# Rounding the last pair of groups on GpSimd and a share of the scaling on ScalarE

## The diff under test

The order of the groups in the last stage becomes 0, 1, 6, 2, 3, 7, 4, 5 for products, copies and stores. GpSimd does the addition and the subtraction of groups 6 and 7, one group at a time, from values that ScalarE has scaled; VectorE still makes their `coarse`, between its own sum and difference of pair 0. For groups 2 and 3 ScalarE makes the scaled magnitude straight from `yT` and the scaled values, and VectorE does two instructions in place of three. The magnitude of group 5 is taken earlier by ScalarE, and those of groups 2 and 3 apart from the above are dropped.

```diff
+        ROUNDED = (0, 1, 6, 2, 3, 7, 4, 5)
...
-            for n in range(G):
-                pe.wait_ge(yq_ready, n // 2 + 1 if n < 4 else n - 1)
-                if n < G - 1:
+            VECTOR_DONE = {0: 1, 1: 1, 2: 2, 3: 2, 4: 3, 5: 4}
+
+            for i, n in enumerate(ROUNDED):
+                if n // 2 == PAIRS - 1:
+                    pe.wait_ge(pool_yq, n % 2 + 1)
+                else:
+                    pe.wait_ge(yq_ready, VECTOR_DONE[n])
+                if i < G - 1:
...
-            for n in range(G - 3, G - 1):
-                magnitudes(Group(0, n))
+            magnitudes(Group(0, G - 2))
+            magnitudes(Group(0, G - 1))
+
+            def scaled_values(q, lo, hi):
+
+                return run(scaled[q][:, lo:hi], yT[:, q * 2 * T + lo:q * 2 * T + hi], ACT.Copy, scale=xmag[:, 2:3])
+
+            act.wait_ge(yT_ready, G)
+            act.wait_ge(scales_ready, 1)
+            scaled_values(PAIRS - 1, 0, T).then_inc(pool_scaled, 1)
+            run(coarse[1][:, :], yT[:, 2 * T:4 * T], ACT.Abs, scale=xmag[:, 7:8]).then_inc(split_coarse, 1)
+            scaled_values(1, 0, 2 * T).then_inc(scaled_ready, 1)
             act.wait_ge(gain_out, 1)
             act.wait_ge(wq_ready, 1)
             run(wout[:, :], wq[:, :], ACT.Copy, scale=xmag[:, 4:5]).then_inc(wout_ready, 1)
-            magnitudes(Group(0, G - 1))
-            for n in range(G):
...
+            scaled_values(PAIRS - 1, T, 2 * T).then_inc(pool_scaled, 1)
+            for i, n in enumerate(ROUNDED):
...
+            q = PAIRS - 1
+            pool.wait_ge(coarse_ready, 2)
+            for half, (lo, hi) in enumerate(((0, T), (T, 2 * T))):
+                pool.wait_ge(pool_scaled, half + 1)
+                nc.gpsimd.tensor_tensor(summed[q][:, lo:hi], scaled[q][:, lo:hi], coarse[q][:, lo:hi],
+                                        ALU.add).then_inc(pool_sum, 1)
+                pool.wait_ge(pool_sum, half + 1)
+                nc.gpsimd.tensor_tensor(yq[q][:, lo:hi], summed[q][:, lo:hi], coarse[q][:, lo:hi],
+                                        ALU.subtract).then_inc(pool_yq, 1)
...
-            sums(0, 0, 2 * T)
+            sums(0, 0, 2 * T, 1)
             v.tensor_scalar(xmag[:, 4:5], xmag[:, 1:2], 1.0 / FP8_MAX, wmag[:, 3:4], ALU.mult, ALU.mult).then_inc(gain_out, 1)
+            coarser(PAIRS - 1)
             differences(0, 0, 2 * T, 1)
-            for q in range(1, PAIRS - 1):
-                coarser(q)
-                sums(q, 0, 2 * T)
-                if q < PAIRS - 2:
-                    differences(q, 0, 2 * T, q + 1)
-                else:
-                    differences(q, 0, T, q + 1)
-                    differences(q, T, 2 * T, q + 1)
-            coarser(PAIRS - 1)
-            sums(PAIRS - 1, 0, T)
-            differences(PAIRS - 1, 0, T, PAIRS)
-            sums(PAIRS - 1, T, 2 * T)
-            differences(PAIRS - 1, T, T + 256, PAIRS + 1)
-            differences(PAIRS - 1, T + 256, 2 * T, PAIRS + 1)
+            least = ROUNDER * LEAST_EXPONENT
+            dve.wait_ge(split_coarse, 1)
+            dve.wait_ge(scaled_ready, 1)
+            v.scalar_tensor_tensor(summed[1][:, :], coarse[1][:, :], least, scaled[1][:, :],
+                                   ALU.max, ALU.subtract).then_inc(sum_done, 1)
+            dve.wait_ge(sum_done, 2)
+            v.scalar_tensor_tensor(yq[1][:, :], coarse[1][:, :], least, summed[1][:, :],
+                                   ALU.max, ALU.subtract).then_inc(yq_ready, 1)
+            coarser(2)
+            sums(2, 0, T, 3)
+            differences(2, 0, T, 3)
+            sums(2, T, 2 * T, 3)
+            differences(2, T, T + 256, 4)
+            differences(2, T + 256, 2 * T, 4)
```

More of the change, by code:

```diff
@@ L134, in build @@
         summed = [sb(f"summed{q}", [128, 2 * T]) for q in range(PAIRS)]
+        scaled = [sb(f"scaled{q}", [128, 2 * T]) for q in range(PAIRS)]
         yq = [sb(f"yq{q}", [128, 2 * T]) for q in range(PAIRS)]
@@ L176, in build @@
             "xmax_part", "xmax_all", "shift_ready", "gain_out", "scales_ready")
+        pool_scaled, pool_sum, pool_yq, split_coarse, scaled_ready = sems(
+            "pool_scaled", "pool_sum", "pool_yq", "split_coarse", "scaled_ready")
         yabs_ready, coarse_ready, sum_done, yq_ready = sems("yabs_ready", "coarse_ready", "sum_done", "yq_ready")
@@ L283, in _ @@
             steps(sp, step)
-            for n in range(G - 1):
-                sp.wait_ge(out_ready, n + 1)
+            for i, n in enumerate(ROUNDED[:-1]):
+                sp.wait_ge(out_ready, i + 1)
                 store_tiles(sp, n)
@@ L290, in _ @@
                     store_ends(sp, 0, 4)
-                if n == 5:
-                    store_ends(sp, 4, 6)
+                if n == 7:
+                    store_ends(sp, 6, 8)
             sp.wait_ge(last_ready, 1)
-            store_ends(sp, 6, 8)
+            store_ends(sp, 4, 6)
             sp.wait_ge(out_done, 16 * (G + 3))
@@ L511, in _ @@
                     pe.wait_ge(out_ready, 1)
[L512 to L516, removed]
+                    mm(ffn_ps[0][:, 0:D], ident, h2[:, (ROUNDED[-1] * NT + 2) * D:(ROUNDED[-1] + 1) * NT * D], start=True, stop=False)
+            product(n, 0, ffn_ps[n], 0, False)
+            product(n, 1, ffn_ps[n], D, True).then_inc(ffn_ready, 1)
+            pe.wait_ge(yq_ready, 5)
+            product(n, 2, ffn_ps[0], 0, True).then_inc(ffn_ready, 1)
         @block.scalar
@@ L615, in step @@
                              bias=col[:, C_BU0 + c:C_BU0 + c + 1])
-                if k.n < G - 1:
+                if k.n in (2, 3, 6):
                     magnitudes(k + -2)
@@ L621, in step @@
                 if k.last():
+                    magnitudes(k + -2)
                     wait(act, offset2_ready, g.n + 1)
@@ L649, in _ @@
             run(wout[:, :], wq[:, :], ACT.Copy, scale=xmag[:, 4:5]).then_inc(wout_ready, 1)
-            magnitudes(Group(0, G - 1))
-            for n in range(G):
-                act.wait_ge(ffn_ready, n + 1)
-                width = NT * D if n < G - 1 else (NT - 1) * D
+            scaled_values(PAIRS - 1, T, 2 * T).then_inc(pool_scaled, 1)
+            for i, n in enumerate(ROUNDED):
+                act.wait_ge(ffn_ready, i + 1)
+                width = NT * D if i < G - 1 else (NT - 1) * D
                 run(h2[:, n * NT * D:n * NT * D + width], ffn_ps[n][:, 0:width], ACT.Copy).then_inc(out_ready, 1)
             act.wait_ge(out_ready, G)
-            store_tiles(act, G - 1)
+            store_tiles(act, ROUNDED[-1])
         @block.gpsimd
@@ L1000, in coarser, with sums @@
             def coarser(q):
-                dve.wait_ge(yabs_ready, 2 * q + 2)
+                dve.wait_ge(yabs_ready, {0: 2, 2: 4, 3: 6}[q])
                 v.tensor_scalar(coarse[q][:, :], yabs[:, q * 2 * T:(q + 1) * 2 * T], xmag[:, 7:8],
                                 ROUNDER * LEAST_EXPONENT, ALU.mult, ALU.max).then_inc(coarse_ready, 1)
-            def sums(q, lo, hi):
-                dve.wait_ge(coarse_ready, q + 1)
+            def sums(q, lo, hi, made):
+                dve.wait_ge(coarse_ready, made)
                 dve.wait_ge(yT_ready, 2 * q + 2)
@@ L1019, in _ @@
             dve.wait_ge(scales_ready, 1)
-            sums(0, 0, 2 * T)
+            sums(0, 0, 2 * T, 1)
             v.tensor_scalar(xmag[:, 4:5], xmag[:, 1:2], 1.0 / FP8_MAX, wmag[:, 3:4], ALU.mult, ALU.mult).then_inc(gain_out, 1)
+            coarser(PAIRS - 1)
             differences(0, 0, 2 * T, 1)
-            for q in range(1, PAIRS - 1):
-                coarser(q)
-                sums(q, 0, 2 * T)
-                if q < PAIRS - 2:
-                    differences(q, 0, 2 * T, q + 1)
-                else:
-                    differences(q, 0, T, q + 1)
-                    differences(q, T, 2 * T, q + 1)
-            coarser(PAIRS - 1)
-            sums(PAIRS - 1, 0, T)
-            differences(PAIRS - 1, 0, T, PAIRS)
-            sums(PAIRS - 1, T, 2 * T)
-            differences(PAIRS - 1, T, T + 256, PAIRS + 1)
-            differences(PAIRS - 1, T + 256, 2 * T, PAIRS + 1)
+            least = ROUNDER * LEAST_EXPONENT
[12 more added lines that the diff above has]
+            differences(2, T + 256, 2 * T, 4)
             dve.wait_ge(ffn_ready, G + 1)
-            v.tensor_copy(h2[:, (G * NT - 1) * D:G * NT * D], ffn_ps[0][:, 0:D]).then_inc(last_ready, 1)
+            v.tensor_copy(h2[:, (ROUNDED[-1] * NT + 2) * D:(ROUNDED[-1] + 1) * NT * D], ffn_ps[0][:, 0:D]).then_inc(last_ready, 1)
 def shape_constants():
```

## What the kernel has to compute

```python
h = tok(x, W, b)                                # patches @ W + b
h = h + attn(layernorm(h), ...)                 # gated attention, 32 sequences of 92 tokens
h = h + ffn(layernorm(h), weight)

def ffn(x, weight):                             # FP8_MAX = 448
    x_scale = FP8_MAX / max(abs(x))             # one maximum over ALL tokens
    x_fp8 = clip(x * x_scale).astype(float8_e4m3fn)
    w_scale = FP8_MAX / max(abs(weight))
    w_fp8 = clip(weight.T * w_scale).astype(float8_e4m3fn)
    return (x_fp8 @ w_fp8.T) * (1 / x_scale / w_scale)
```

## The kernel as it stood

| | before |
|---|---|
| median of 3 runs | 103.49 us (103.48 to 103.56) |
| profiled execution, its time | 103.62 us |
| its span in the trace | 101.7 us |
| granted TensorE clock | 1.0 throughout |
| busy: TensorE / VectorE / ScalarE / GpSimd | 91% / 80% / 63% / 44% |
| last maximum of all tokens known to ScalarE and VectorE (scale ready) | 87.96 us |
| last VectorE copy of a product ends | 98.89 us |

### Its profile

One profiled execution on the slowest core, in us unless ns is written; L12 is line 12 of the kernel. 1 busy time (PEld: TensorE's weight loads), 2 busy tenths in 40 slices (PEclk: granted clock), 3 DMA queues, 4 the chain that ended last, 5 costly groups with the idle time before them and its releaser, 6 DMA issues.

```text
span 101.7 us, 2055 instructions
## 1 busy us (share of the span) xinstructions
PE 92.7 (91%) x674; PEld 82.1 (81%) x674; DVE 81.7 (80%) x298; ACT 64.2 (63%) x149; POOL 44.8 (44%) x58
## 2 busy tenths in 40 slices
PE   5986997999999999999999999999999999947870
PEld 2562696999999999999999999999899965546650
DVE  4579468669789969988996999499994999799950
ACT  3504689694884977597398769968827334535540
POOL 1075537436169439926943992880725033000000
PEclk9999999999999999999999999999999999999999
DMA  2950023050050014005002100300000000003484
GB/s 58 322 154 0 0 54 94 10 148 0 0 126 22 0 47 111 0 0 142 12 3 47 27 0 0 74 6 0 3 0 0 6 0 3 0 0 102 127 229 134
DMA packets 6492, 5.25 MB, mean 52 GB/s; under 512 B 849, under 2 KB 6353, under 8 KB 6482
## 3 DMA queue, kind: packets, MB, share of 16 engines
q1 hardware_dynamic: 6064, 4.93, 18.2%
q10 hardware_dynamic: 418, 0.20, 0.7%
HBM read 2.30 MB, written 1.51 MB: 37 GB/s over the span
## 4 chain that ended last, share of the span: by engine, by line
PE 73%; DVE 14%; issue 3%; ACT 3%; DMA 3%; DVEq 0%
PE bank L446 14%; PE bank L472 11%; PE bank L309 8%; PE bank L311 8%; PE bank L310 7%; PE bank L396 6%; PE bank L341 5%; PE bank L414 4%; DVE summed L1009 4%; DMA wtok<-tok_w 3%; PE bank L431 2%; PE bank L361 2%; PE bank L501 2%; DVE coarse L1003 2%; PE bank L401 1%
## 5 line engine op out<-in xcount | busy, mean ns | idle before, releaser
L446 PE MATMUL bank<-kern,vv 92*128 92x92 f32 x128 | 15.6, 275 | 0.0
L674 POOL TENSOR_TENSOR pcos<-base,con 128x368 f32<-128x368 f32 x8 | 7.8, 975 | 17.5 <-ACT base L532 17.5
L446 PEld LDWEIGHTS bank<-kern,vv 92*128 92x128 f32 x128 | 14.9, 192 | 0.4 <-issue 0.2
L532 ACT ACTIVATE uT<-bank,col 128x368 f32<-128x368 f32 x16 | 8.2, 565 | 8.4 <-PE bank L311 8.4
L692 POOL TENSOR_TENSOR rr<-powin,expo 128x3 f32<-128x3 f32 x8 | 7.2, 902 | 11.4 <-DVE powin L843 11.3
L472 PE MATMUL bank<-wo,prod 128*128 128x128 f32 x96 | 12.0, 275 | 0.0
L472 PEld LDWEIGHTS bank<-wo,prod 128*128 128x128 f32 x96 | 11.8, 191 | 0.0
L588 ACT ACTIVATE xn<-bank,nmrx,rxg 128x128 f32<-128x128 f32 x24 | 9.3, 460 | 3.7 <-DVE nmrx L887 3.7
L699 POOL TENSOR_SCALAR yn<-h,rr,nmr 128x128 f32<-128x128 f32 x18 | 9.3, 528 | 1.1 <-DVE nmr L848 0.6
L798 DVE SCALAR_TENSOR_TENSOR prod<-bank,uT 128x368 f32<-128x368 f32 x16 | 8.4, 532 | 1.7 <-PE bank L446 1.6
L712 POOL TENSOR_TENSOR rr<-powin,expo 128x6 f32<-128x6 f32 x7 | 9.2, 1318 | 1.2 <-DVE powin L911 1.2
(11 more groups left out here) (116 smaller groups left out, 232.7 us busy)
## 6 DMA issues: line engine op xcount, KB each, us to landing
xT<-patches SPq DMA_DIRECT2D x8, 184.0 KB, 2.6
bswp<-base SPq DMA_DIRECT2D x14, 92.0 KB, 2.1
out<-h SPq DMA_DIRECT2D x7, 128.0 KB, 1.9
wuv<-uv_t SPq DMA_DIRECT2D x1, 320.0 KB, 3.1
out<-h SPq DMA_DIRECT2D x1, 224.0 KB, 2.6
out<-h SPq DMA_DIRECT2D x2, 112.0 KB, 2.3
con<-consts SPq DMA_DIRECT2D x1, 156.0 KB, 3.6
wo<-o_t SPq DMA_DIRECT2D x1, 128.0 KB, 3.1
```

Of the source, the lines that this page charges most:

```text
L446: last = mm(per_batch(kv_ps[c], b), vv[g.par][:, b, c * 128:(c + 1) * 128], per_batch(kern[g.par], b), start=True, stop=True)
L532: run(to, src, ACT.Silu, **kw).then_inc(silu_done, 1)
```

## Forecast, written ahead of the run

VectorE was taken to bound the last stage before the change, TensorE after it. The sum was 103.49 - 1.15 (earlier last copy) + 0.05 (stores), 102.4 us, 8 times in 10 between 101.9 and 102.95 us.

## On the chip

The kernel now needs 0.77% more time.

The changed kernel takes 104.49 us (median of 7 runs, 103.99 to 104.68) against 103.53 us of the kernel before (7 runs, 103.48 to 104.11): a ratio of 1.0077, 95% interval 1.0054 to 1.0099. It is slower. The forecast was 102.4 us. The profiled execution took 104.68 us with a span of 102.9 us, against 103.62 and 101.7 before; it is the slowest of the seven, and the median run has a span of 102.7 us, so differences read from this trace are up to 0.2 us larger than between the medians.

A forecast was written before the change was run, and what follows sets the result against it.

The forecast's parts named there:

- VectorE bounds the last stage: In the kernel before, TensorE's 48 product records run from 90.54 to about 98.57 us, waiting 4.3 us for VectorE's roundings.
- four instructions of 0.99 us: Last stage: GpSimd starts at 89.95 us and needs four instructions of some 0.99 us, giving group 7 at 94.0.
- TensorE then is the bound: Last stage after the change: every source is there in time, so TensorE's 48 records of 0.12 us set the pace.
- the last copy starts 1.15 us earlier: End of the last stage: the last copy starts at 97.45 instead of 98.60 us.
- crowded stores: Main queue: 4.8 us of packets fit between 92.4 us and the end; may cost 0.1 us, 0.05 in the sum.
- instead of 92.0: Last stage: GpSimd has group 6 ready at 92.0 us, before TensorE asks for it at 92.4.
- strongest rival: Last stage: GpSimd and VectorE delay each other in memory, 2 us per GpSimd instruction, end at 104.9 us; slower: chance 0.06.
- ask for group 6 at 92.4 and pair 1 at 93.1: Last stage: TensorE asks for group 6 at 92.4 us (ready 92.0) and pair 1 at 93.1 (ready 92.8).
- The last pair on VectorE: Last stage: the change takes the last pair, about 3.6 us, off VectorE.
- The 4.3 us of waiting for VectorE: Last stage of the kernel before: TensorE and its weight loads wait 4.3 us for VectorE's roundings.
- The first product was forecast at 90.95 us: Start of the last stage's products: first `yq` at about 90.80 instead of 90.40 us, first product at about 90.95.
- some 0.7 for the residual tile, the starts and the step to the copy: TensorE's last stage: beyond 48 x 0.12, adds 0.15, 0.25 for the residual tile and small group starts; copy at 97.45 us.

## Review

### Why the prediction was wrong

The forecast was 102.4 us, 1.1 us faster, by this chain: VectorE bounds the last stage; GpSimd takes one pair off it, with four instructions of 0.99 us, early enough that TensorE never waits; TensorE then is the bound, the last copy starts 1.15 us earlier, and crowded stores cost 0.05 us. Measured were 104.49 us after 103.53 before, slower by 0.77% (interval 0.54 to 0.99%).

**The main cause: GpSimd and VectorE, whose instructions overlap in this stage with their inputs in the on-chip memory (SBUF), hold each other up, so GpSimd finishes group 6 at 93.85 us instead of 92.0, and TensorE stands still for 1.43 us in front of it.** The step that failed is "GpSimd needs four instructions of some 0.99 us". Next to VectorE they took 2.33, 1.44, 0.98 and 1.06 us, 5.8 in place of 4.0. With the two engines made to work one at a time, each took 0.88 us, and VectorE's instructions fell from 1.49 to 0.93 and from 1.02 to 0.41 us. With GpSimd's part left out (zeros for its two groups), and all else of the change in place, the kernel took 102.67 us. The trace reads as turns: the first sum begins at 90.01, while VectorE runs two instructions with two inputs in SBUF until 91.60, and ends 0.74 us after them; VectorE's next, begun at 91.63, lasts 0.56 us longer than alone, and so on in turn. That they take turns at a shared read port is an inference from these overlaps; the slowing in company, and its absence alone, were measured. The Trainium skill, SBUF — State Buffer, "Who interferes with whom", says that a VectorE instruction with two SBUF inputs contends with a GpSimd instruction that reads SBUF, and that of two contending instructions the one that comes second is blocked rather than slowed. The trace agrees that they contend, with 2.33 against 0.88 us, but not in every case on who waits: a VectorE instruction that began at 90.68, 0.67 us after the GpSimd sum, was not held and took 0.92 us, though the sum had begun first. The `coarse`, with one tensor input in bf16, was held up as well (1.02 against 0.41 us); the same section counts the two-port modes of VectorE among those that contend, and which mode ran is not shown by a trace.

**Why the evidence for 0.99 us did not hold.** The prediction had seen this danger as its strongest rival and put it aside, because in the long part of the kernel GpSimd needed 0.99 us while VectorE was busy too. But a mean over GpSimd's own instructions says nothing of what overlapped with what, nor of what the other engine paid. What VectorE ran beside these GpSimd sums of 128x368 was mostly reading a PSUM bank (such as the gate, 0.53 us, with `bank` among its inputs). Where an instruction with both inputs in SBUF did start under such a sum, the kernel before already shows the cost. Its timeline, at two places of the long part:

```profile
39.12 0.99 POOL L683 TENSOR_TENSOR psin<-bswp,con 128x368 f32<-128x368 f32 x1
39.43 0.70 DVE L848 SCALAR_TENSOR_TENSOR nmr<-mv,rr 128x3 f32<-128x3 f32 x1
...
72.12 0.98 POOL L683 TENSOR_TENSOR psin<-bswp,con 128x368 f32<-128x368 f32 x1
72.20 1.30 DVE L806 SCALAR_TENSOR_TENSOR qT<-pcos,col,tq 128x368 f32<-128x368 f32 x1
```

A VectorE instruction on three columns takes 0.70 us and ends at 40.13, as the GpSimd one ends at 40.11; free of it the same line takes 0.15 us. One on 128x368 takes 1.30 us at 72.20, where the median of that line is 0.59. GpSimd held, VectorE waited: so GpSimd's time looked clean, and the price stood in a row of the other engine.

Two SBUF inputs are not enough for it in every case. Beside GpSimd's power on six columns, also with its inputs in SBUF, the kernel before has VectorE instructions of that kind at their usual time, and the power at its usual 1.32 us:

```profile
41.80 1.32 POOL L712 TENSOR_TENSOR rr<-powin,expo 128x6 f32<-128x6 f32 x1
...
42.32 0.58 DVE L814 SCALAR_TENSOR_TENSOR qT<-psin,col,qT 128x368 f32<-128x368 f32 x1
```

So VectorE does not pay for the whole time of whatever GpSimd runs: a long computation on few columns left it free. The other order was not free: a power on three columns that began at 64.07, 0.07 us after such a VectorE instruction, took 1.25 us in place of its median of 0.85. No run tells where the border lies.

The prediction's price for the rival that came true was also reckoned wrong. It took 2 us for each instruction and the end of group 7 as the bound, and so 104.9 us; what happened was 1.85 us of lateness in group 6, which stands third in the order, and group 7, done at 95.95, was not waited for. That 104.9 lies near the measured 104.49 is luck.

**The order made the lateness count.** The forecast had TensorE ask for group 6 at 92.4 and pair 1 at 93.1, with all at hand. In fact pair 1 was ready at 93.12 and had to wait for group 6. With group 6 behind pair 1 in the order of products, copies and stores, and nothing else altered, the kernel took 103.69 us, 0.80 less, and equal to the kernel before within the interval (ratio 0.9988 to 1.0051).

**The stores were mis-sized.** They were to cost 0.05 to 0.1 us; the tail from the start of the last copy to the end of the span grew by 1.34 us, from 3.10 to 4.44 (up to 0.2 us of it because the profiled execution was the slowest of the seven). TensorE's gain and loss nearly cancelled at the last copy (0.14 us earlier), so the slowdown itself shows up here: behind the stall six groups pass at TensorE's pace, 0.80 MB in place of 0.43 MB are left when the last copy starts, and the DMA engines run nearly full. With 168 KB fewer to store and as many stores, the kernel took 103.92 us, 0.57 less. A smaller part, 0.52 of the 1.34 us, is SyncE: it issues its last five stores back to back, some 0.5 us apart, and the last one comes 0.84 us after the start of the last copy in place of 0.32. The prediction had set the queue's total packet time against the whole stretch to the end; what counts is how much is still to be written, and still to be issued, when the last copy is done. Even with GpSimd's part left out the tail was 4.05 us, and of 1.85 us gained at the last copy 0.92 reached the time.

**Readings that did not enter the sum.** The last pair on VectorE was put at about 3.6 us; the trace of the kernel before has it from 94.98 to 97.76, 2.8 us, and its `coarse` (0.41 us) stays on VectorE. The 4.3 us of waiting for VectorE add those of TensorE's products (2.4 us, 1.4 of them before the first product) and of its weight loads (1.9 us), which lie over each other in time.

**What held.** The first product was forecast at 90.95 us and came at 90.91. VectorE is relieved, and where nobody delays it TensorE is the bound: without GpSimd's part it ran from 90.89 to 96.75 us, which is 0.7 us sooner than forecast (the last copy was put at 97.45): from the first product to the last copy it took 5.86 us, only 0.1 over the 48 x 0.12 = 5.76 us of the records, where the forecast had added some 0.7 for the residual tile, the starts and the step to the copy. That this run's 102.67 us lies close to the 102.4 forecast rests on two misses that offset each other, TensorE sooner and the stores longer.

What stays open: how much of the 1.82 us between the changed kernel and the one without GpSimd's part is TensorE's waiting for group 6, and how much VectorE's own slowing. The chain of waits of the changed kernel holds only GpSimd and TensorE from 90 us to the last copy, and after its first product TensorE has no wait for VectorE in the trace, which speaks for the first; no run parts them.

### What to carry to other kernels

Before work goes from VectorE to GpSimd, look at which instructions will run at the same time, and whether VectorE's of that stretch take both inputs from SBUF: if GpSimd streams whole tensors beside them, reckon the two in a row, not side by side (beside GpSimd's power on six columns VectorE lost nothing here). A mean duration from a stretch where the overlaps are different does not settle it; look for lines of either engine whose longest instruction takes far more than the median one. And give a group whose source is uncertain a late place in an in-order engine's queue, and reckon the end from the bytes still to be stored, and the stores still to be issued, when the last result is copied.

### What the runs showed of the hardware

- A GpSimd sum of two 128x368 tensors in SBUF took 0.88 us alone, with a bf16 operand or without, and up to 2.33 us beside VectorE; VectorE's instructions took 1.49 in place of 0.93 and 1.02 in place of 0.41 us beside it. The Trainium skill, GPSIMD Engine Reference, section 3.1, gives 4497 ns for such an instruction on 2048 f32 elements; scaled by the element count that would be an estimate of 0.81 us, near the 0.88 measured.
- After 2.78 us without work TensorE's products were slower: 18 records took 3.39 us at a granted clock of 0.63 in that stretch, and 2.17 us in the changed kernel at 1.00, where TensorE had stood 1.73 us before the stage's first product and 1.43 us before group 6.
- The changed kernel's time is less steady than that of before: 103.99 to 104.68 us over 7 runs, where all but one of the 7 of before lie between 103.48 and 103.61. In the later series of 19 the kernel before has two runs far off as well, 104.31 and 105.10. No run tells why.
